# Attention 1 of a two-layer attention and mixture-of-experts kernel: the mask matmuls moved behind the transposed score products

### What does this kernel compute?

```python
    def _L1_xattn_ref(Q, K, V, Wq, bq, Wk, bk, Wv, bv, Wo, bo):
        ...
        q = proj(Q, Wq, bq) / scale
        k = proj(K, Wk, bk) / scale
        v = proj(V, Wv, bv)
        scores = jnp.einsum('bhqd,bhkd->bhqk', q, k)
        i = jnp.arange(S)[:, None]
        j = jnp.arange(S)[None, :]
        scores = jnp.where(j <= i, scores, -jnp.inf)
        attn = jax.nn.softmax(scores, axis=-1)
        out = jnp.einsum('bhqk,bhkd->bhqd', attn, v)
        out = out.transpose(0, 2, 1, 3).reshape(B, S, D)
        return out @ Wo + bo
    ...
    x = x + _L0_xattn_ref(_layernorm(x, axis=-1), ctx_1024, ctx_1024, L0_xattn_Wq, L0_xattn_bq, L0_xattn_Wk, L0_xattn_bk, L0_xattn_Wv, L0_xattn_bv, L0_xattn_Wc, L0_xattn_bc, L0_xattn_Wo, L0_xattn_bo)
    x = x + _L0_ffn_ref(_layernorm(x, axis=-1), L0_ffn_gate_w, L0_ffn_w_up, L0_ffn_w_down, L0_ffn_expert_bias)
    x = x + _L1_xattn_ref(_layernorm(x, axis=-1), ctx_1024, ctx_1024, L1_xattn_Wq, L1_xattn_bq, L1_xattn_Wk, L1_xattn_bk, L1_xattn_Wv, L1_xattn_bv, L1_xattn_Wo, L1_xattn_bo)
    x = x + _L1_ffn_ref(_layernorm(x, axis=-1), L1_ffn_Wg, L1_ffn_Wup, L1_ffn_bup, L1_ffn_Wdown, L1_ffn_bdown)
```

### What was edited?

The mask matmuls leave `scores` and become a function of their own, which is called behind `scores_turned`; the order in a third goes from S, M, T, X to S, T, M, X. The signal to VectorE (`s_psum`) stays on the last mask matmul. No matmul is added or dropped.

```diff
             def attention1():
                 job = Spare(pe)
+                TILES = (((3, 0),), ((2, 0),), ((1, 0), (0, 256)))
 
                 def scores(n, part):
...
                     unit = spair[k % 2]
-                    tiles = ((3, 0),) if part == 0 else ((2, 0),) if part == 1 else ((1, 0), (0, 256))
-                    for q, at in tiles:
+                    for q, at in TILES[part]:
                         for a in range(2):
                             rows = slice(a * 64, a * 64 + KROWS)
                             pe.matmul(unit[:, a, at:at + (q + 1) * P], qst[rows, half % 3, r, q * P:(q + 1) * P],
                                       kst[rows, half % 3, r, 0:(q + 1) * P], start=(at == 0), stop=False)
+
+                def mask_scores(n, part):
+                    unit, tiles = spair[(3 * n + part) % 2], TILES[part]
                     for q, at in tiles:
                         for a in range(2):
                             last = pe.matmul(unit[:, a, at + q * P:at + (q + 1) * P], ident_b[:, :], causal_b[:, :], start=False,
...
                             scores(n, part)
                         if 0 <= m < PAIRS:
                             scores_turned(m, part)
+                        if n < PAIRS:
+                            mask_scores(n, part)
                         if part == 0 and s in (0, 4) and 4 <= n <= PAIRS:
                             turn_maxima(n // 4 - 1)
```

### Where does the old version spend its time?

The page is one execution under the profiler, slowest core; times in us unless marked ns, Lnnn a source line. Parts: engine busy times, 40 slices in busy tenths (PEclk is TensorE's granted clock), DMA queues, the critical chain, the costliest instruction groups (busy, mean ns, idle before and its releaser), DMA issues.

```text
span 1156.5 us, 21399 instructions
## 1 busy us (share of the span) xinstructions
PE 921.9 (80%) x6458; PEld 740.7 (64%) x6458; DVE 776.7 (67%) x1916; ACT 574.8 (50%) x1103; POOL 298.6 (26%) x273
## 2 busy tenths in 40 slices
PE   4959607999943588989989852499999999998994
PEld 2535506899831244544555521499999999998894
DVE  2474647999945455565565235488888988887893
ACT  0524306888721044444534510476666766766772
POOL 1005050333211102121524353022232332332111
PEclk9766758999976598987988875699999999998997
DMA  7002047777754655371540124778878888787883
GB/s 227 23 1 75 0 168 213 236 240 230 224 201 117 85 125 78 102 120 39 148 75 35 44 75 145 222 223 236 229 211 235 229 221 241 203 232 214 257 261 64
DMA packets 132832, 182.28 MB, mean 158 GB/s; under 512 B 17921, under 2 KB 96834, under 8 KB 132770
## 3 DMA queue, kind: packets, MB, share of 16 engines
q1 hardware_dynamic: 115058, 153.07, 46.0%
q0 software_dynamic: 14208, 23.67, 9.7%
q10 hardware_dynamic: 3504, 4.80, 1.2%
HBM read 140.78 MB, written 40.35 MB: 157 GB/s over the span
## 4 chain that ended last, share of the span: by engine, by line
PE 31%; DMA 23%; DVE 18%; issue 15%; ACT 5%; POOL 4%; SPq 2%; DVEq 1%; POOLq 0%; ACTq 0%
DMA out<-ysb,desti 14%; PE bank L885 4%; PE oacc L715 4%; DMA token_y<-ysb,desti 3%; PE bank L899 2%; PE sT L704 2%; DVE wup L1524 2%; DMA qst<-qk_rows 2%; PE spair L685 2%; PE spare L732 2%; PE bank L639 2%; PE spare L782 2%; DVE wdn L1530 1%; DVE ysb L1582 1%; POOL sorted_x L1180 1%
## 5 line engine op out<-in xcount | busy, mean ns | idle before, releaser
L885 PE MATMUL bank<-xT,wup 128*128 128x256 f32 (+1 forms) x2232 | 275.7, 283 | 13.0 <-DVE xT L1536 13.0
L885 PEld LDWEIGHTS bank<-xT,wup 128*128 128x128 f32 x2232 | 269.7, 194 | 16.6 <-DVE xT L1536 12.8
L899 PE MATMUL bank<-wdn,hid 128*128 128x256 f32 x1884 | 243.1, 288 | 4.0 <-DVE wdn L1530 4.0
L899 PEld LDWEIGHTS bank<-wdn,hid 128*128 128x128 f32 x1884 | 232.7, 194 | 4.3 <-DVE wdn L1530 4.3
L1199 POOL DMA_INDIRECT out<-ysb,desti x59 | 112.1, 1900 | 309.3 <-ACT ysb L1038 275.9
L1645 DVE TENSOR_REDUCE nm<-spair 128x2 f32<-128x1024 f32 (+3 forms) x128 | 100.9, 819 | 71.2 <-PE spair L689 70.8
L1022 ACT ACTIVATE hraw<-bank,bup 128x256 f32<-128x256 f32 (+1 forms) x280 | 108.0, 442 | 70.5 <-PE bank L885 70.5
L992 ACT ACTIVATE wup<-wraw_up 128x1024 fp32r<-128x1024 f32 (+1 forms) x116 | 98.5, 883 | 61.2 <-DMA wraw_up<-in_up 61.2
L1084 ACT ACTIVATE pT<-sT 128x384 f32<-128x384 f32 (+1 forms) x192 | 91.9, 524 | 65.9 <-PE sT L704 65.3
L1544 DVE TENSOR_TENSOR hid<-hraw,hid 128x512 fp32r<-128x512 f32 (+1 forms) x186 | 113.3, 609 | 6.4
L1530 DVE TENSOR_TENSOR wdn<-wraw_down,wdn 128x1024 fp32r<-128x1024 f32 (+1 forms) x116 | 114.7, 1005 | 2.4 <-ACT wdn L1002 2.4
(11 more groups left out here) (209 smaller groups left out, 1123.5 us busy)
## 6 DMA issues: line engine op xcount, KB each, us to landing
wraw_up<-in_up SPq DMA_DIRECT2D x93, 512.0 KB, 4.7
wraw_down<-in_L_ffn_Wdown SPq DMA_DIRECT2D x70, 512.0 KB, 5.1
wraw_down<-in_dn SPq DMA_DIRECT2D x23, 512.0 KB, 4.6
xsc<-sorted_x SPq DMA_DIRECT2D x40, 264.0 KB, 3.0
kst<-qk_rows SPq DMA_DIRECT2D x48, 128.0 KB, 4.5
qst<-qk_rows SPq DMA_DIRECT2D x48, 128.0 KB, 6.8
bdn<-in_L_ffn_bdown SPq DMA_DIRECT2D x35, 128.0 KB, 3.8
pT<-token_y SPq DMA_DIRECT2D x4, 1024.0 KB, 11.4
```

The source lines that it names most:

```text
L885: last = pe.matmul(bank[1 + ch][:, m * W:(m + 1) * W], wup[par][:, w, c * L["H"] + h * P:c * L["H"] + (h + 1) * P], xT[par][:, v, c * W:(c ...
L899: last = pe.matmul(bank[5 + par][:, t * D:(t + 1) * D], hid[par][:, v, (h * n + t) * P:(h * n + t + 1) * P], wdn[par][:, w, h * D:(h + 1) ...
```

### What were the times without the change?

| | |
|---|---|
| median of 3 runs | 1165.73 us |
| profiled execution | 1158.23 us, span 1156.5 us |
| TensorE matmuls (PE) | 921.9 us busy, 80% |
| VectorE (DVE) | 776.7 us, 67% |
| ScalarE (ACT) | 574.8 us, 50% |
| S, line 685 | 256 matmuls, 49.4 us busy, 27.4 us of idle before them |
| T, line 704 | 256 matmuls, 57.5 us busy, 7.8 us of idle before them |
| reduction to row maxima, line 1645 | 128, 100.9 us busy, 819 ns mean |

### Did it help?

The edit saved 0.61% of the run time.

The changed kernel takes 1155.62 us (median, 1148.44 to 1164.42) against 1162.74 us for the kernel before (1158.15 to 1172.08) in the comparison: ratio 0.9939, 95% interval 0.9918 to 0.996, that is 7.1 us less.

What follows compares the result with a forecast made beforehand. TensorE was taken to bound attention 1 most of the time. Saving 0.26 us in each of 65 thirds, about 17 us, left about 10 gained and 3 to 4 lost: 6 us, so 1159.5 us, range 1150 to 1168.

Steps and rivals of the forecast that it cites:

- TensorE is the limit in attention 1: Attention 1: TensorE limits most of the time, 38.45 of 40 us busy against VectorE's 24.32, so matmul groups' start-to-start cost counts.
- S directly ahead of T saves 0.09 us: Attention 1, S matmuls: 0.43 us for two 512-wide when the mask follows; about 0.09 us saved per third.
- The reason given: S and T neighbours in attention 1: second head's rows seemingly still run while the first head's go on to the next product.
- T a little cheaper: Attention 1, T matmuls: leaving the 128-row mask for T costs time; some 0.06 us saved on T per third.
- The mask 0.11 us cheaper: Mask matmuls, put ahead of X or the values in about 65 thirds: 0.11 us saved in each.
- About two fifths of the thirds are bound by something else: Thirds bound by the spare bank, query/key split or maxima's DMA: nothing gained; about 10 us gain left overall.
- The later mask: Mask ends behind T, some 0.2 us later, delaying VectorE's reduction and emptying of the spare bank: 3 to 4 us lost.
- The way to the slower side: Some 40 bound thirds each wait the full 0.4 us, 16 us, with half the gain: about 1173 us; slower chance 0.14.

### Why was the prediction right?

The forecast was 1159.5 us, 6 us less; measured were 7.1 us less (ratio 0.9939, 0.9918 to 0.996; a second comparison gave 0.9915, 0.9882 to 0.9948). The main cause of the gain: TensorE changes less often between products on 48 or 50 rows and products on all 128. Before, a third of a step with a job behind it made four such changes (into S, into the mask, into T, into the job), now two. The time from S to the job fell from 1.09 to 0.79 us. With one of each pair of mask matmuls put back between S and T and the rest as in the change, it was 1.09 us again, and the kernel took 1.0081 times the time of the one before (1.0041 to 1.0121). In the profiles attention 1 took 295.6 us with that kernel and 289.0 with the change, both with 87.1 us at half the TensorE clock, so the clock does not explain this difference. Against the kernel before (295.9 us, with 93.7 at half clock) it may have given a part: by whole executions 2 to 5 us of the 7.1, an estimate. The number came out so near partly by luck, as errors in several steps offset each other.

- **TensorE is the limit in attention 1, so group times count.** Right. With no instruction added or removed, the stretch from the first S to the last read of the values' sums shortened from 295.9 to 289.0 us (288.4 in a second profile).
- **S directly ahead of T saves 0.09 us.** Right: 0.43 to 0.34 us for 512 columns, 0.38 to 0.28 for 384.
- **The reason given, that the second head's rows still run while the first head's go on, is wrong.** The two heads' products begin together: the timeline for 20 ns around the start of a group already has both matmuls. What the trace shows at a change of row count is that the next group's weights are not loaded ahead. In the kernel before, at full clock and with no wait in between, the weights of the mask behind S and those of T behind the mask always began within 5 ns of their matmul. In the change, where T stands directly behind S, they begin 0.175 us ahead of it in the median. The Trainium skill, page "TensorEngine Tiling (Array Packing)", section "Tiling Modes", states that changing the tiling mode, and not just the tile, drains the engine. The trace agrees, with 0.12 to 0.15 us for each change that was saved. A kernel whose masks used only the 64 rows of their head, in the old order, took 0.80 us from S to the job, as the change does: the kind of rows decides, not the order. It ran 1159.23 us (ratio 0.9972, 0.9939 to 1.0006), with a lower clock in attention 1 (0.79 and not 0.84).
- **T a little cheaper (0.06 us estimated).** Undersized for 512 columns, 0.44 to 0.33 us; about right for four products of 256, 0.38 to 0.32.
- **The mask 0.11 us cheaper in about 65 thirds.** About right ahead of a job (0.21 to 0.12 us, or 0.33 to 0.23 with four), but of the 66 thirds with something behind them 11 go on to the products with the values, where four masks still take 0.33 us. There a third gained 0.15 us, not 0.26. These errors cancel: 43 x 0.30 + 12 x 0.24 + 11 x 0.15 = 17 us of group time at full clock, where 17 was said.
- **About two fifths of the thirds are bound by something else and gain nothing, which leaves 10 of the 17 us.** Right in size. The kernel before has 41 waits of TensorE in these 96 thirds. TensorE's waits for VectorE grew by 7.6 us (19.2 to 26.8; 6.4 in the second profile). With masks on 64 rows in the old order, where nothing is delayed, they also grew, by 4.5 us, since a faster TensorE comes earlier to what VectorE still holds.
- **The later mask takes back another 3 to 4 us.** Right that lateness costs something, but probably oversized. A kernel in the old order in which VectorE only waited for T before each reduction was 1.0046 times as long (1.0013 to 1.0079), 5.4 us, for a delay of 0.44 us. The change delays the mask's end by only 0.14 us (0.34 + 0.33 + 0.12 us after the start of S and not 0.44 + 0.21), not by 0.2; in proportion that is 1.7 us, an estimate. One place where lateness may show is a transpose into the spare bank that now waits 0.42 us for VectorE's normalisation, behind a reduction, and did not wait before.
- **What the forecast left out** is the granted clock. From the first to the last S the change gained 10.6 us (252.1 to 241.5), but that part also had 16.8 us less at half clock (76.6 to 59.8), so the agreement with 17 less 7.6 proves little; with one mask of each pair put back it took 249.8 us at 66.6. The steps behind the last S took 47.5 us and not 43.8. Over eight profiles of seven kernels this end goes with the clock and not with the kernel: 43.8 us with 17 us at half clock, 45.0 and 45.8 with 20.5, 46.8 with 24, and 47.5 to 48.5 with 27. TensorE was idle there for 8.0 us before and 8.2 after, so no wait made it longer.
- **The way to the slower side** (each of some 40 bound thirds waits the full 0.4 us, 16 us) did not come: TensorE's waits for VectorE grew by 7.6 us.

### What carries over to other kernels?

Group matmuls by the number of rows they use, and count the borders between groups: each border saved gave 0.12 to 0.15 us here. Before moving a matmul, look at what it signals; here a signal 0.44 us later cost 5.4 us (1.5 to 9.2) when that alone was changed. A matmul that looks cheap to remove may not give its time back: compare the granted clock of the stretch before calling such a version a loss.

### What did the runs show of the hardware?

- Less work on the array went with a lower granted clock. With the masks on 64 rows, or with none, attention 1 ran at 0.79 to 0.80 of full clock, 116 to 125 us of 296 at half speed; with all masks in any order, 0.84 to 0.85, 88 to 94 us. So the kernel with no mask at all, which does strictly less, took 1156.15 us (ratio 0.9925, 0.9894 to 0.9957), no faster than the change. These are one profile of each of three such kernels and five profiles of four kernels with full masks. The mean clock of whole executions, over 10 to 33 runs each, is 0.844 to 0.847 in the three and 0.850 to 0.860 in the four. What in the work the clock answers to was not tested.
- The weights of a group were loaded ahead only where the group before it used the same kind of rows: with T directly behind S a median of 0.175 us ahead, for a job behind the mask 0.05 us, and for the mask behind S or T behind the mask within 5 ns of the matmul (places at full clock without a wait). The time from S to the job followed the number of borders between kinds of rows: 1.09 us with three, whether both masks stood between S and T or one, and 0.79 us with one.
- Two mask matmuls on the 64 rows of their head moved the start of T by only 0.04 us; on 128 rows, with a border on either side, by 0.21. The T behind them took 0.42 and 0.44 us.
- Products with 128 rows but 32 columns of weights (the values) are no cheap neighbour for the mask: 0.33 us for four masks ahead of them, 0.23 ahead of a job with 128 columns. Their weights too began only with their matmul, within 2 ns.
